# A sandwich layer on eight cores: the second gate and up weight block in a buffer of its own, and the last quarter's normalisation taken from the PSUM banks

**Profiler page.** One profiled execution on the slowest core, in us unless ns is written; L12 is line 12 of the kernel. 1 busy time (PEld: TensorE's weight loads), 2 busy tenths in 40 slices (PEclk: granted clock), 3 DMA queues, 4 the chain that ended last, 5 costly groups with the idle time before them and its releaser, 6 DMA issues.

```text
span 2806.0 us, 40003 instructions; the slowest of 8 cores (2790.8 to 2806.0 us)
## 1 busy us (share of the span) xinstructions
PE 2730.9 (97%) x14010; PEld 1210.0 (43%) x14010; DVE 1372.1 (49%) x1759; ACT 1461.2 (52%) x1551; POOL 105.7 (4%) x179
## 2 busy tenths in 40 slices
PE   5899999999999999999999999999999999999998
PEld 2444455444333333333333334544444444444443
DVE  3551455553788888877888886620000000000015
ACT  3565566665999999998999994320000000000011
POOL 0000000000000000000000000000000000011100
PEclk9999999999999999999999999999999999999999
DMA  7643333331011001144011006454443433349535
GB/s 180 158 124 80 112 130 133 123 136 60 17 13 16 13 13 17 13 72 74 16 31 43 13 9 100 151 105 76 75 72 64 75 69 67 60 94 135 73 51 195
DMA packets 100193, 214.66 MB, mean 76 GB/s; under 512 B 35272, under 2 KB 64456, under 8 KB 88464
## 3 DMA queue, kind: packets, MB, share of 16 engines
q0 software_dynamic: 50272, 91.91, 20.3%
q1 hardware_dynamic: 49440, 120.14, 14.1%
q10 hardware_dynamic: 288, 0.04, 0.0%
HBM read 281.62 MB, written 22.35 MB: 108 GB/s over the span
## 4 chain that ended last, share of the span: by engine, by line
PE 87%; DVE 5%; DMA 4%; ACT 2%; issue 2%; DVEq 0%; POOL 0%; ACTq 0%; SPq 0%; POOLq 0%
PE S_ps L1128 14%; PE yT_ps L1085 13%; PE opb L1253 11%; PE gu L1224 11%; PE gu L1236 10%; PE kq_ps L1002 10%; PE v_ps L975 7%; PE cps L1192 4%; DVE pacc_sb L620 2%; PE dn_ps L1103 2%; PE tp_ps L958 2%; DMA wv_sb<-wvT 1%; PE ssq_ps L1009 1%; PE gu L1240 1%; PE t_ps L1207 1%
## 5 line engine op out<-in xcount | busy, mean ns | idle before, releaser
L872 ACT ACTIVATE P_sb<-S_ps 128x1536 bf16<-128x1536 f32 (+1 forms) x683 | 936.7, 1464 | 66.6 <-PE S_ps L1128 63.9
L620 DVE TENSOR_TENSOR pacc_sb<-P_sb,pacc_sb 128x1536 f32<-128x1536 bf16 x320 | 562.3, 1757 | 33.3 <-ACT P_sb L872 6.2
L1128 PE MATMUL S_ps<-qth,KV_sb 128*128 128x512 bf16 x2048 | 554.8, 379 | 3.2 <-DVE KV_sb L480 2.0
L1085 PE MATMUL yT_ps<-P_sb,KV_sb 128*128 128x512 bf16 x2048 | 553.9, 379 | 0.1
L929 ACT ACTIVATE hid<-gu 128x512 bf16<-128x512 f32 x86 | 51.4, 597 | 574.5 <-PE gu L1241 574.5
L715 DVE TENSOR_TENSOR hid<-hid,gu 128x512 bf16<-128x512 bf16 x86 | 59.1, 687 | 580.8 <-ACT hid L929 580.8
L1224 PE MATMUL gu<-xn2T,wg_sb 128*128 128x512 bf16 x1376 | 313.5, 381 | 4.1 <-DMA wu_sb<-wu_r 4.1
L1236 PE MATMUL gu<-xn2T,wu_sb 128*128 128x512 bf16 x1376 | 311.0, 379 | 0.0
L1085 PEld LDWEIGHTS yT_ps<-P_sb,KV_sb 128*128 128x128 bf16 x2048 | 200.0, 98 | 243.3 <-issue 1.9
L1253 PE MATMUL opb<-wdq_sb,hid 128*128 128x512 bf16 x1376 | 302.4, 379 | 0.0
L1128 PEld LDWEIGHTS S_ps<-qth,KV_sb 128*128 128x128 bf16 x2048 | 165.8, 97 | 308.2 <-issue 184.9
(11 more groups left out here) (127 smaller groups left out, 1967.7 us busy)
## 6 DMA issues: line engine op xcount, KB each, us to landing
xa<-x_my SPq DMA_DIRECT2D x70, 1024.0 KB, 5.8
wg_sb<-wg_r POOLq DMA_DIRECT2D x43, 512.0 KB, 5.2
wu_sb<-wu_r POOLq DMA_DIRECT2D x43, 512.0 KB, 7.2
wdq_sb<-wd POOLq DMA_DIRECT2D x40, 512.0 KB, 8.7
KV_sb<-wq_r POOLq DMA_DIRECT2D x16, 512.0 KB, 7.2
rdn_sb<-rdd SPq DMA_DIRECT2D x32, 256.0 KB, 4.7
wo_sb<-woT POOLq DMA_DIRECT2D x16, 512.0 KB, 6.3
out<-xa SPq DMA_DIRECT2D x8, 1024.0 KB, 5.6
```

What stands on the lines that cost most here:

```text
L620: v.tensor_tensor(pacc_sb[:, :], P[:, :], pacc_sb[:, :], ALU.add).then_inc(pacc_done, 1)
L872: a.activation(P_sb[X % 8][:, 0:n], S_ps[X % 2][:, 0:n], AF.Exp).then_inc(e_done, 1)
L1085: mm = te.matmul(yT_ps[:, :], KVh[:, u // (2 * NKV), NT + kt * 128:NT + (kt + 1) * 128], P_sb[X % 8][:, (T % 3) * 512:(T % 3 + 1) * 512], ...
L1128: mm = te.matmul(S_ps[i % 2][:, (T % 3) * 512:(T % 3 + 1) * 512], KVh[:, h // NKV, kt * 128:(kt + 1) * 128], qth[h % 2][:, qb * 512:(qb + ...
```

**Starting point.**

| what | us |
|---|---|
| time, median of 3 runs (2807.47, 2811.56, 2811.73) | 2811.56 |
| the profiled execution's own time | 2807.62 |
| its span, core 1 (the slowest) | 2806.0 |
| spans of cores 0, 2, 4, 6 | 2792.5, 2793.2, 2790.8, 2797.8 |
| spans of cores 3, 5, 7 | 2801.7, 2803.0, 2803.0 |
| TensorE matmul busy | 2730.9 (97%) |
| ScalarE, VectorE, GpSimd busy | 1461.2, 1372.1, 105.7 |

**Reference program.**

```python
def attn(x):                       # (1, 8192, 2048), 16 heads of 128, 4 key/value heads
    q, k, v = x @ Wq.T, x @ Wk.T, x @ Wv.T        # split into heads
    q, k = rms_norm(q), rms_norm(k)
    y = softmax(q @ k.T * 128 ** -0.5) @ v
    vn = v / norm(v)
    y = y - sum(y * vn) * vn
    return y @ Wo.T
def ffn(x):                        # 2048 -> 5504 -> 2048
    w = top-2 of 8 weights from sigmoid(x @ W_router)
    gate = x @ W_gate + lora(x) + expert_lora(x, w)
    up   = x @ W_up   + lora(x) + expert_lora(x, w)
    h = silu(gate) * up
    return h @ W_down + lora(h) + expert_lora(h, w)
x = x + layernorm(attn(layernorm(x)))
x = x + layernorm(ffn(layernorm(x)))
```

**Modification.** The buffer of gate and up block 1 moves to where stage B keeps its last reciprocals and products (`R0 + 79488`), and it is asked for right behind the low-rank weights, ahead of the wait for stage C's last matmul. Blocks 2 and 3 move into the two places at `R0`. In the last quarter VectorE takes the statistics from the PSUM bank and computes the shift itself; ScalarE copies the bank afterwards, for tiles 0 to 6. The last tile isn't copied: VectorE applies scale and shift to its columns 1536 to 2047 from the bank, ScalarE scales the other three blocks of 512 columns into `scd`, GpSimd adds the residual to the first of them and VectorE to the two others, and each of the four is stored by itself, that of GpSimd from ScalarE's queue.

```diff
-    WGU = [GAP0, R0, R0 + 8192, R0 + 16384]
+    WGU = [GAP0, R0 + 79488, R0, R0 + 8192]
...
+    scd = at(R0 + 79488, "scd", [128, 3 * 512], F32)
...
-        for q in range(NMY):
+        for q in range(NMY - 1):
...
-        s.wait_ge(out_stored, 32 * NMY)
+        q = NMY - 1
+        for n, c in enumerate((3, 1, 2)):
+            s.wait_ge(out_done, 2 * q + n + 1)
+            s.dma_start(out=out[q * 128:(q + 1) * 128, c * 512:(c + 1) * 512],
+                        in_=x2r[q % 3][:, c * 512:(c + 1) * 512]).then_inc(out_stored, 16)
+        s.wait_ge(out_stored, 32 * q + 48)
+        s.wait_ge(outg_stored, 16)
...
+        gate_up(1)
         g.wait_ge(wo_done, 4 * NMY)
-        for n in range(1, 4):
+        for n in range(2, 4):
             gate_up(n)
...
+        q = NMY - 1
+        x2 = x2r[q % 3][:, 0:512]
+        g.wait_ge(x2_in[q % 3], 16 * (q // 3 + 1))
+        g.wait_ge(scaled_done, 1)
+        g.tensor_tensor(x2, x2, scd[:, 0:512], ALU.add).then_inc(outg_done, 1)
...
-        for j in range(NQ):
+        for j in range(NQ - 1):
             for q in range(NMY):
-                b = q % 2
                 v.wait_ge(ffn_done, j * NMY + q + 1)
                 v.bn_stats(bst3[:, q * 24 + 6 * j:q * 24 + 6 * j + 6],
                            ffn_sb[:, q * D + j * 512: q * D + (j + 1) * 512]).then_inc(fst_done, 1)
-                if j == NQ - 1:
-                    v.wait_ge(fst_done, j * NMY + q + 1)
-                    v.bn_aggr(ln3[b][:, 0:2], bst3[:, q * 24:(q + 1) * 24]).then_inc(d_var, 1)
-                    v.wait_ge(d_var, q + 1)
-                    v.tensor_scalar(ln3[b][:, 4:5], ln3[b][:, 0:1], -1.0, None, ALU.mult).then_inc(d_neg, 1)
-                    v.wait_ge(x2_in[q % 3], 16 * (q // 3 + 1))
-                    v.wait_ge(d_rstd, q + 1)
-                    for hf in range(2):
-                        x2 = x2r[q % 3][:, hf * 1024:(hf + 1) * 1024]
-                        v.tensor_scalar(x2, x2, 1.0, ln3[b][:, 5:6], ALU.mult, ALU.add).then_inc(dve_seq, dv.up())
-                        v.wait_ge(dve_seq, dv.n)
-                        v.scalar_tensor_tensor(x2, ffn_sb[:, q * D + hf * 1024: q * D + (hf + 1) * 1024], ln3[b][:, 3:4],
-                                               x2, ALU.mult, ALU.add).then_inc(out_done, 1)
+        def shift_scale(q, src):
+            b = q % 2
+            v.bn_stats(bst3[:, q * 24 + 18:q * 24 + 24], src).then_inc(fst_done, 1)
+            v.wait_ge(fst_done, (NQ - 1) * NMY + q + 1)
+            v.bn_aggr(ln3[b][:, 0:2], bst3[:, q * 24:(q + 1) * 24]).then_inc(d_var, 1)
+            v.wait_ge(d_var, q + 1)
+            v.tensor_scalar(ln3[b][:, 4:5], ln3[b][:, 0:1], -1.0, None, ALU.mult).then_inc(dve_seq, dv.up())
+            v.wait_ge(dve_seq, dv.n)
+            v.wait_ge(d_rstd, q + 1)
+            return v.scalar_tensor_tensor(ln3[b][:, 5:6], ln3[b][:, 4:5], ln3[b][:, 3:4], nshift[:, q:q + 1], ALU.mult, ALU.add)
+        for q in range(NMY - 1):
+            b = q % 2
+            v.wait_ge(q_done, (NQ - 1) * NMY + q + 1)
+            shift_scale(q, ops[q][:, :]).then_inc(dve_seq, dv.up())
+            v.wait_ge(x2_in[q % 3], 16 * (q // 3 + 1))
+            v.wait_ge(dve_seq, dv.n)
+            v.wait_ge(ffn_done, (NQ - 1) * NMY + q + 1)
+            for hf in range(2):
+                x2 = x2r[q % 3][:, hf * 1024:(hf + 1) * 1024]
+                v.tensor_scalar(x2, x2, 1.0, ln3[b][:, 5:6], ALU.mult, ALU.add).then_inc(dve_seq, dv.up())
+                v.wait_ge(dve_seq, dv.n)
+                v.scalar_tensor_tensor(x2, ffn_sb[:, q * D + hf * 1024: q * D + (hf + 1) * 1024], ln3[b][:, 3:4],
+                                       x2, ALU.mult, ALU.add).then_inc(out_done, 1)
+        q = NMY - 1
+        b = q % 2
+        x2q = lambda c: x2r[q % 3][:, c * 512:(c + 1) * 512]
+        v.wait_ge(q_done, NQ * NMY)
+        shift_scale(q, ops[q][:, :]).then_inc(d_shift, 1)
+        v.wait_ge(x2_in[q % 3], 16 * (q // 3 + 1))
+        v.wait_ge(d_shift, 1)
+        v.tensor_scalar(x2q(3), x2q(3), 1.0, ln3[b][:, 5:6], ALU.mult, ALU.add).then_inc(dve_seq, dv.up())
+        v.wait_ge(dve_seq, dv.n)
+        v.scalar_tensor_tensor(x2q(3), ops[q][:, :], ln3[b][:, 3:4], x2q(3),
+                               ALU.mult, ALU.add).then_inc(out_done, 1)
+        for c in range(1, 3):
+            v.wait_ge(scaled_done, c + 1)
+            v.tensor_tensor(x2q(c), x2q(c), scd[:, c * 512:(c + 1) * 512], ALU.add).then_inc(out_done, 1)
...
+        def last_norm(q):
+            b = q % 2
+            if q < NMY - 1:
+                a.wait_ge(fst_done, (NQ - 1) * NMY + q + 1)
+                a.activation(ffn_sb[:, (q + 1) * D - 512:(q + 1) * D], ops[q][:, :], AF.Copy).then_inc(ffn_done, 1)
+            a.wait_ge(d_var, q + 1)
+            if q >= 2:
+                a.wait_ge(out_done, 2 * (q - 1))
+            rstd(ln3[b][:, 3:4], ln3[b][:, 1:2], ln3[b][:, 2:3], 1.0, ln_eps).then_inc(d_rstd, 1)
         for j in range(NQ):
             for q in range(NMY):
+                if j == NQ - 1:
+                    last_norm(q)
+                    continue
                 a.wait_ge(q_done, j * NMY + q + 1)
                 a.activation(ffn_sb[:, q * D + j * 512: q * D + (j + 1) * 512], ops[q][:, :], AF.Copy).then_inc(ffn_done, 1)
-                if j == NQ - 1:
-                    b = q % 2
-                    a.wait_ge(d_var, q + 1)
-                    if q >= 2:
-                        a.wait_ge(out_done, 2 * (q - 1))
-                    rstd(ln3[b][:, 3:4], ln3[b][:, 1:2], ln3[b][:, 2:3], 1.0, ln_eps).then_inc(act_seq, ac.up())
-                    a.wait_ge(d_neg, q + 1)
-                    a.wait_ge(act_seq, ac.n)
-                    a.activation(ln3[b][:, 5:6], ln3[b][:, 4:5], AF.Identity, scale=ln3[b][:, 3:4],
-                                 bias=nshift[:, q:q + 1]).then_inc(d_rstd, 1)
+        q = NMY - 1
+        b = q % 2
+        a.wait_ge(d_shift, 1)
+        for c in range(3):
+            a.activation(scd[:, c * 512:(c + 1) * 512], ffn_sb[:, q * D + c * 512: q * D + (c + 1) * 512], AF.Identity,
+                         scale=ln3[b][:, 3:4], bias=ln3[b][:, 5:6]).then_inc(scaled_done, 1)
+        a.wait_ge(outg_done, 1)
+        a.dma_start(out=out[q * 128:(q + 1) * 128, 0:512], in_=x2r[q % 3][:, 0:512]).then_inc(outg_stored, 16)
```

More of the change, by code:

```diff
@@ L243, in build @@
     x2_in = [sem(f"x2_in{i}") for i in range(3)]
-    d_var, d_neg, d_rstd, out_done, out_stored = sem("d_var"), sem("d_neg"), sem("d_rstd"), sem("out_done"), sem("out_stored")
+    d_var, d_rstd, out_done, out_stored = sem("d_var"), sem("d_rstd"), sem("out_done"), sem("out_stored")
+    d_shift = sem("d_shift")
+    scaled_done, outg_done, outg_stored = sem("scaled_done"), sem("outg_done"), sem("outg_stored")
     dve_seq = sem("dve_seq")
```

**After the run.** Run time stayed within half a per cent, down by 0.2%.

The kernel after takes 2805.56 us against 2811.2 us before (medians of 22 runs each): ratio 0.998, 95% interval 0.9971 to 0.9989, that is 5.6 us (0.2%) less. The profiled execution took 2802.01 us. Medians are over all runs, ratios leave disturbed runs out.

A forecast was written before the change was run, and what follows sets the result against it. TensorE, busy 97% of the span, bounds the kernel, and the slowest core sets the time. With weight waits gone and 3.0 us off the end, core 7 ends near 2796.6 against 2806.0: 9.3 us less, 2802.3 us, range 2797 to 2807.

The forecast's parts named there:

- The end: After TensorE's last matmul: eviction, statistics, VectorE's two halves and the store were to shrink by 3.0 us in all.
- The weight wait: Stage D's second gate pass on core 1: starts 4.13 us late for weights; with its slower run, 6.8 us lost.
- slow pass: Core 1's second gate pass after waiting for weights: 6.32 us where core 7 takes 3.61, so 2.71 us lost.
- Core 7, forecast at 3.4: Core 7's loss at the second gate pass: 2.87 + 0.56 = 3.4 us, to be saved by asking earlier.
- The next limit: Stage D's start: the last tile's normalised rows, ready at 1841.1, just before the earlier gate pass ends at about 1842.3.
- three engines in place of one about 1.7: Last tile's end: sharing VectorE's two halves among three engines was to save about 1.7 us.
- Statistics ahead of the eviction: After the last matmul: taking statistics from the PSUM bank was to save 0.7 us.
- the smaller last store: At the span's end: smaller stores of the last tile were to save about 0.2 us.
- the shift on VectorE: Last tile's end: computing the shift on VectorE was to save 0.4 us.
- The two ends that the prediction names: Profiled span's end: 2806.0 before; after the change core 7, then the slowest, near 2796.6, core 1 near 2796.2.
- the earlier pass: Stage D's second gate pass, started without its wait for weights: forecast to end at about 1842.3.
- The weights' part: Stage D: the saving from asking for the second weight block in stage C, 6.4 us of the forecast.

**Why the prediction was right, and where its sizes were off.**

The main cause of the gain is the weight block that is there in time. Before the change, the four cores that waited for the second gate pass's weights took 962.3 to 965.6 us from the first gate pass to the last matmul (stage D); after it every core takes 958.6. With the weight part alone the kernel took 0.9968 (0.9941 to 0.9995) of the time before. With only the last tile's end changed, the wait was there again, stage D took up to 965.9 us, and the kernel took 0.9984 (0.995 to 1.0018) of the time. The two intervals overlap, so that the times don't rank the parts; the stretches do. The end gives 1.9 us of the 5.6 by its rows, which leaves 3.7 for the weights, with what they cost in stage C already taken off.

- **The weight wait: the mechanism was right, and its size on the two cores that were read.** Forecast were 6.8 us on the slowest core, 4.13 of waiting and 2.71 of a slow pass; the slowest core's stage D fell by 7.0. Core 7, forecast at 3.4, had taken 3.7 us over 958.6. The slow pass is a clock cost: the granted clock was 0.50 (1.2 GHz) in the 6 us around the pass that followed the wait. The next limit that was named, a wait for the last tile's normalised rows, didn't come: they were ready 1.2 us before the pass ended.
- **The end: mis-sized, 1.9 us in place of 3.0.** The step that failed is "three engines in place of one about 1.7", for which the prediction shows no working: the application of scale and shift shrank only from 4.19 to 3.36 us, by 0.83. Statistics ahead of the eviction saved 0.68 and the smaller last store 0.22, both as forecast; the shift on VectorE saved 0.16 in place of 0.4. ScalarE's scalings took 0.80 us each, where its eviction of as many columns had taken 0.60, so that VectorE stood 0.27 us, and VectorE's first addition took 1.15 us beside GpSimd's, 0.68 after it. With GpSimd's addition moved to VectorE all three took 0.68 us, and the last operation came 0.2 us sooner. The Trainium skill says in "SBUF — State Buffer" that a VectorE instruction with two SBUF inputs contends with a GpSimd instruction that reads SBUF (under "Who interferes with whom"), and that the second one to issue then fully blocks until the first finishes (under "Summary: rules for kernel authors"). The trace agrees in the order, and nearly in the size: VectorE's addition was issued at 2796.00, GpSimd's ended at 2796.60, and 0.55 us later VectorE's was done, 0.47 us late where a full block would have made it 0.60.
- **Stage C (the output projection ahead of stage D): a term that the prediction didn't have.** It took the block as free. In stage C, SyncE's queue stores each finished tile's rows and reloads the residual rows of the next tile but one into the same buffer, while GpSimd's queue loads the low-rank weights and now the block behind them, whose gate half landed 33.6 us after the ask. The first of these reloads landed in 9.1 to 13.6 us by core in the profiled executions of four kernels that asked early, in those of three that did not in 7.6 to 10.9; the second in 5.9 to 12.1, against 4.7 to 7.6. Where the first took 12.9 us or more, VectorE waited 2.6 to 4.8 us for it: 4 of 32 cores, while without the early ask none of 24 waited over 1.0. With the block asked for when half of stage C's products were done, it landed in 5.2 to 7.6 us, still in time, and no reload was late. With 2 MB of copies more in the rush every core waited, and stage C grew by 14.5 us. The Trainium skill says in "DMA: Bandwidth & Descriptors", under "Issuing engines are not separate DMA queues", that DMAs started by the sync and the GpSimd engine run on the same 16 DMA engines and interleave, and this case agrees: with the block in GpSimd's queue SyncE's second reload took 9.6 us in the mean, without it 6.2.
- **How the terms add up in the two profiled executions.** The slowest core began stage C 0.8 us earlier, took 4.2 us longer in it (131.9 against 127.7, with the late reload of 4.8), 7.0 less in stage D, and 1.9 less at the end: 5.5 less, which is 2806.0 to 2800.5.

So the forecast of 9.3 us met 5.6 (3.1 to 8.2 by the interval): the time lies inside the range, and the saving was forecast too high by more than the noise. (The two ends that the prediction names, 2806.0 and 2796.6, differ by 9.4, and the earlier pass would have ended at 1842.4, not 1842.3; neither matters.) Of the 3.7 us that are missing, 1.1 are the end. How the rest is shared stays open. The weights' part, 6.4 us of the forecast, isn't far off on the cores themselves: taking away what each core's stage D had over 958.6 shortens the slowest core by 6.7 us in the profiled execution before, and by 5.4 in that of the kernel with only the end changed. Crowding is shown, but its price is not: stage C took 126.9 us in the mean over cores with the early ask and 126.4 without, and single kernels of either kind differ by more than that (126.4 to 127.6, and 126.1 to 126.8); on a core that it hits it costs up to 4.8 us of waiting. Stage C also has long cases of another kind, one of 131.0 us without the early block, whose cause wasn't looked for. And the forecast read one execution, while the slowest core changes from one execution to the next (core 1 before, core 6 after). The intervals of the timed runs are too wide to part the shares.

**What to carry to other kernels.**

Where the slowest of eight cores sets the time, price a change by each core's stretch, since a wait that only some cores have is worth less than its largest case, and a clock that falls after the wait belongs to its price. A load that is asked for earlier need not be free: see what is in flight at the new place, and ask behind the rush if there is still time. (Here that kept the reloads in time; that the kernel gets faster by it isn't shown.) Before work is split on VectorE and GpSimd, look whether both read two tensors from SBUF, as these additions did, and price each engine's operation by its own form.

**What the hardware showed that was not expected.**

- A VectorE addition of 128x512 f32 took 1.152 us beside a GpSimd addition and 0.68 alone.
- A reload of 1 MB on SyncE's queue took longer beside GpSimd's loads, mostly without a wait: with the block's 1 MB more in the queue the second reload took 9.6 us in the mean in place of 6.2, and 28 of 32 cores waited 1.1 us or less for any reload; with 2 MB of DRAM copies on top it took 18.3, and all eight cores waited 11.2 to 18.2 us.
- Waits of 2.28, 2.52 and 2.70 us on TensorE in stage C were each followed by 16 matmuls that took 5.30 us in place of 3.62, at a granted clock of 0.68 in the mean over them; a wait of 2.44 us (with the weight part alone, core 6) and one of 2.87 (before, core 7) were not, and the clock stayed at 1.00. The length of the wait alone doesn't tell which.
